# Moving edge-record scatters from an expert loop to the stage before it: 224 early ones become 280

## What was changed

One constant: 280 records instead of 224 are issued in the MLP's block. `PER_TILE` follows from it: (392 - 280) / 56 = 2 records in each tile of the expert loop instead of (392 - 224) / 56 = 3. The same 392 indirect DMAs are made, in the same order.

```diff
-        EDGES_EARLY = 224
+        EDGES_EARLY = 280
         PER_TILE = (T1 - EDGES_EARLY) // T2
         assert EDGES_EARLY + PER_TILE * T2 == T1
```

## The computation

```python
edge_index = jnp.stack([src, dst])
x = x + L0_gnn(layernorm(x), edge_index, ...)    # segment_sum over dst, then a 4-layer MLP with batch norm and elu
x = x + L0_ffn(layernorm(x)[None], ...)[0]       # 8 experts, top 2, H = 682:
#   h1 = einsum('nc,ehc->neh', flat, w1); h3 = einsum('nc,ehc->neh', flat, w3)
#   y = einsum('neh,ech->nec', silu(h1) * h3, w2); out = einsum('ne,nec->nc', gates, y)
x = x + L1_gnn(layernorm(x), ..., edge_index)    # attention over edges: segment_sum over src
x = x + L1_ffn(layernorm(x)[None], ...)[0]       # top-k tokens by a learned weight, gelu MLP
```

## Where the time went without the edit

| | |
|---|---|
| time, median of 3 runs | 2248.42 us (2247.02 to 2248.84) |
| profiled execution | 2247.02 us |
| its span in the profile | 2245.3 us |
| mean granted TensorE clock | 0.805 of full speed |
| TensorE matmul (PE) busy | 1834.9 us (82%) |
| VectorE (DVE) busy | 1380.3 us (61%) |
| GpSimd (POOL) busy | 1342.6 us (60%) |
| ScalarE (ACT) busy | 662.0 us (29%) |
| all 392 records, `rec_d<-rec,posd` at L596 | 391.4 us busy, 999 ns each, and 120.6 us of issue between them |
| 56 `fetch`, L1017 | 57.1 us busy, 1020 ns each |
| 56 `give`, L1026 | 90.2 us busy, 1611 ns each |

### Profiler output for the unedited kernel

One profiled execution on the slowest core, in us unless ns is written; L12 is line 12 of the kernel. 1 busy time (PEld: TensorE's weight loads), 2 busy tenths in 40 slices (PEclk: granted clock), 3 DMA queues, 4 the chain that ended last, 5 costly groups with the idle time before them and its releaser, 6 DMA issues. The chain is left out here.

```text
span 2245.3 us, 36739 instructions
## 1 busy us (share of the span) xinstructions
PE 1834.9 (82%) x9636; PEld 1309.9 (58%) x9637; DVE 1380.3 (61%) x3195; ACT 662.0 (29%) x1301; POOL 1342.6 (60%) x1358
## 2 busy tenths in 40 slices
PE   2899988888899797751999999848888888885788
PEld 2777767676344344651766666646666566653666
DVE  6776654444665785888333333347777777776666
ACT  4000000000454665535333333332111111112764
POOL 3777777774477775012677777717777777773000
PEclk8555555555899799855999999967898988996999
DMA  8333333332000302180122222251111111113002
GB/s 242 101 105 103 105 104 105 105 105 68 1 1 1 58 1 81 34 314 12 30 38 38 38 38 38 32 127 31 28 29 28 28 28 28 29 28 7 1 1 58
DMA packets 95354, 131.98 MB, mean 59 GB/s; under 512 B 34959, under 2 KB 66334, under 8 KB 95293
## 3 DMA queue, kind: packets, MB, share of 16 engines
q0 software_dynamic: 57312, 87.64, 17.9%
q1 hardware_dynamic: 37981, 43.65, 6.6%
HBM read 109.24 MB, written 21.96 MB: 58 GB/s over the span
## 5 line engine op out<-in xcount | busy, mean ns | idle before, releaser
L497 PE MATMUL psA<-oh,G 128*128 128x128 f32 x1568 | 441.5, 447 | 63.7 <-DMA G<-xn_d,gat_i 32.8
L1608 POOL DMA_INDIRECT g<-tab_d,recs x416 | 395.5, 951 | 161.4 <-issue 126.5
L596 POOL DMA_INDIRECT rec_d<-rec,posd x392 | 391.4, 999 | 163.1 <-issue 120.6
L312 POOL DMA_INDIRECT G<-xn_d,gat_i x392 | 377.2, 962 | 145.4 <-issue 137.3
L497 PEld LDWEIGHTS psA<-oh,G 128*128 128x128 f32 x1568 | 350.2, 312 | 155.0 <-issue 97.2
L1757 PE MATMUL psS<-vv,oh 128*125 128x260 f32 x832 | 290.0, 496 | 88.3 <-DVE acc L1689 88.3
L840 PE MATMUL psZ<-z,W 128*128 (+1 forms) x1344 | 264.1, 359 | 26.0 <-DVE z L739 26.0
L1757 PEld LDWEIGHTS psS<-vv,oh 128*125 128x125 f32 x832 | 160.3, 225 | 186.6 <-DVE acc L1689 160.3
L447 DVE TENSOR_TENSOR accT<-accT,psA 128x256 f32 x392 | 165.0, 421 | 166.7 <-PE psA L497 140.6
L642 ACT ACTIVATE z<-psZ,vec 128x500 f32 (+2 forms) x112 | 70.7, 633 | 639.2 <-PE psZ L833 529.3
L840 PEld LDWEIGHTS psZ<-z,W 128*128 128x128 f16 x1344 | 124.5, 98 | 165.7 <-issue 38.5
(11 more groups left out here) (318 smaller groups left out, 2464.1 us busy)
## 6 DMA issues: line engine op xcount, KB each, us to landing
raw<-in_L_ffn_w SPq DMA_DIRECT2D x16, 682.0 KB, 10.8
g<-tab_d,recs POOLq DMA_INDIRECT x416, 2.5
G<-xn_d,gat_i POOLq DMA_INDIRECT x392, 2.7
rec_d<-rec,posd POOLq DMA_INDIRECT x392, 2.1
raw<-in_L_ffn_w SPq DMA_DIRECT2D x16, 384.0 KB, 10.9
wst<-in_L_gnn_W SPq DMA_DIRECT2D x9, 512.0 KB, 6.6
x<-in_x SPq DMA_DIRECT2D x5, 560.0 KB
xn_d<-x SPq DMA_DIRECT2D x5, 560.0 KB
```

Of the source, the lines that this page charges most:

```text
L312: pool.indirect_dma_start(out=G[:, i, :], out_offset=None, in_=xn_d, in_offset=bass.IndirectOffsetOnAxis(ap=gat_i[:, t:t + 1], axis=0)).th ...
L497: last = nc.tensor.matmul(psA[i // 2][:, i % 2, h, :], G[:, i, 128 * h:128 * (h + 1)], oh[:, i, :], start=True, stop=True)
L596: pool.indirect_dma_start(out=rec_d.rearrange("p (t r) -> (p t) r", r=2), out_offset=bass.IndirectOffsetOnAxis(ap=posd[:, t:t + 1], axis=0 ...
L1608: pool.indirect_dma_start(out=g3[:, n % BODY, j, :], out_offset=None, in_=tab_d, in_offset=bass.IndirectOffsetOnAxis(ap=recs[:, t, 1:2], a ...
```

## Measured

Slower: a run takes 0.57% more time than it did.

The change made the kernel slower: 2258.97 us (median of 6, 2256.9 to 2265.33) against 2248.63 us before, a ratio of 1.0057 with a 95% interval of 1.0042 to 1.0073.

A forecast was written before the change was run, and what follows sets the result against it. GpSimd was taken to bound the expert loop before, TensorE after, and not the MLP block until the added records outlast its idle time. Terms: -18.2 - 1.5 + 12.3 = -7.4 us, so 2241 us, range 2235 to 2247 us.

The forecast's parts named there:

- a gain of 19.7 us in the expert block: Expert block: 18.2 us from the loop's results at 6.56 us a step, plus 1.5 us from GpSimd trailing the last result less.
- That the records would outlast the idle time, and hold up all engines: MLP block's end: 56 records at 1.327 us take 74.3 us against 62.01 us idle, so everything behind starts 12.3 us later.
- That TensorE would become the bound of the expert loop: Expert loop: one record less cuts GpSimd's tile from 7.01 to 5.74 us, leaving TensorE the bound at 6.56 us.
- That its tile takes 6.56 us: Expert loop: TensorE's first two results are 6.56 us apart; 55 steps at that take 360.8 instead of 379.0 us, gaining 18.2.
- That GpSimd would trail the last result less: End of the expert block: GpSimd no longer trails the last result, worth an estimated 1 to 2 us, summed as 1.5.
- The strongest way to the other side: Added records slowed to about 1.6 us each; MLP block ends 28 us late; with 19.7 us given back, 2257 us.

## Review

### Why the prediction was wrong

The forecast was 2241 us, 7.4 us faster: a loss of 12.3 us at the end of the MLP block against a gain of 19.7 us in the expert block. The kernel became about 10 us slower. **The main cause is GpSimd overrunning the MLP block's end.** With the 56 added records GpSimd's records took 79.6 us longer, and it needed 4.9 us more to end the block, where the other engines left it 62.0 us; all of them then waited. From the first record to the block's end the changed kernel took 22.4 us more. A kernel that had this lateness alone, with the expert loop's three records a tile kept, took 2269.1 us against 2246.5 us, 22.6 us more. The lighter loop and its end gave back only 9.5 us. So the forecast missed on both sides by the same amount, 10 us too little loss and 10 us too much gain.

**That the records would outlast the idle time, and hold up all engines: right, but undersized by 10.1 us.** Two terms were missed.

- 5.3 us: each of the 56 was priced at 1.327 us, the average of the first 224 records. They took 79.6 / 56 = 1.42 us. An average over a long block was applied to a stretch with other work beside it; the records of the kernel before ended at 884.84 us, ahead of the last layer's work, so its rows gave the rates beside earlier layers (1.27 to 1.43 us, taken over 28 records at a time) and not this one. Two things slowed the added records. Each line below is of the changed kernel's timeline:

```profile
888.17 0.97 POOL L596 DMA_INDIRECT rec_d<-rec,posd  x1 [3.65 <-issue]
...
906.10 0.66 DVE L731 SCALAR_TENSOR_TENSOR yb<-eb,yb 128x500 f32<-128x500 f32 x1
906.14 1.46 POOL L596 DMA_INDIRECT rec_d<-rec,posd  x1 [0.30 <-issue]
...
907.91 0.97 POOL L596 DMA_INDIRECT rec_d<-rec,posd  x1 [0.30 <-issue]
908.61 1.29 DVE L739 SCALAR_TENSOR_TENSOR z<-yb,z 128x500 f32 x2
909.18 0.97 POOL L596 DMA_INDIRECT rec_d<-rec,posd  x1 [0.30 <-issue]
...
910.42 0.66 DVE L731 SCALAR_TENSOR_TENSOR yb<-eb,yb 128x500 f32<-128x500 f32 x1
910.46 1.47 POOL L596 DMA_INDIRECT rec_d<-rec,posd  x1 [0.30 <-issue]
```

From the end of the 224th record the 56 took 80.2 us, against 71.1 us at the undisturbed 1.27 us each. Of these 9 us more, 3.35 us are a single pause ahead of the 226th record, 3.65 us instead of 0.30 us. A pause of 3.65 to 5.79 us stands ahead of the same record in each of the five kernels that issue more than 224 in this block. It falls beside the start of the loads of the experts' weights (from 882.8 us on); its cause is not shown. The other 5.6 us are slower records: in the last layer every third takes 1.47 us instead of 0.97 us, and three records with their issue take 4.32 us, the period of VectorE's work on one piece (906.10 to 910.42 us). With no record beside it, in the kernel before, VectorE's period was 4.27 us, so it seems to be VectorE that sets this pace and the records that fall in with it. From 944.65 us on, when VectorE had nearly finished, every record took 0.96 or 0.97 us. In the kernel with three records a tile kept it is two records of three that take 1.20 us each, beside other instructions of VectorE, and the sum is nearly the same, 5.5 us. The coupling is seen; by what VectorE holds the records up was not tried here. The Trainium skill's page "SBUF — State Buffer", section "Who interferes with whom", says that VectorE instructions with two inputs in SBUF contend with a GpSimd instruction that reads SBUF. The trace agrees in part: the slow records above stand beside L731, which is of that kind, but the record at 909.18 us took only 0.97 us beside L739, which is of that kind too.

- 4.9 us: GpSimd's last instruction was taken as the block's end. In the kernel before, 0.33 us lay between VectorE's last instruction and its first of the next block, and this was silently taken over to GpSimd. With GpSimd last, the next block started 4.88 us after its last record. With a wait for all records to land and a memset behind them, it started 4.89 us after the memset, so the landing is not what takes it. GpSimd's sequencer carries out a DRAIN at the end of the block. Its row in the kernel before and in the changed kernel (duration in ns, start in us):

```profile
L584 POOLq DRAIN  x1: 25355/25355/25355, 869.0 to 869.0; - x1
...
L584 POOLq DRAIN  x1: 19882/19882/19882, 948.2 to 948.2; - x1
```

In the changed kernel it ended at 948.2 + 19.9 = 968.1 us, 4.6 us behind the end of the last record at 963.44 us. In the kernel before it ended at 894.4 us, 9.5 us behind the last record, unseen in the time because it lay within the 62 us: that GpSimd needs time to end this block could be read ahead, though not that it would be 4.9 us. The Trainium skill's page "Perfetto Trace Analysis", section "DMA Instruction — SWDGE (GPSIMD)", warns that such an instruction's end in the profile is the end of writing descriptors and not of the transfer; that held here (1.25 us more to land), but does not account for the 4.9 us.

Together: 12.3 + 5.3 + 4.9 = 22.5 us, against 22.4 us measured.

**That TensorE would become the bound of the expert loop: right. That its tile takes 6.56 us: wrong, and worth 11.5 us.** The forecast took the step between the first two results for TensorE's pace and reckoned a gain of 18.2 us over 55 steps; it was 6.7 us. TensorE's loop turns every four tiles, and the step over a turn takes 7.7 us instead of 6.48 to 6.65 us, so that its pace is 6.82 us. With eight tiles to a turn the long step moved to every eighth tile. The forecast had also set GpSimd's 7.01 us against the mean of 6.89 us between results without asking why they differ: the four gathers in store let TensorE run ahead. The first 25 steps took 170.8 us before and 170.6 us after, so GpSimd held TensorE back only behind them, and 6.5 us of the gain lie in the last 30 steps. The kernel before showed both. Its fourth step, between the two results below, took 7.75 us. And in its row of the transposes TensorE waited for a gather this long in all, which bounds what a lighter GpSimd can give within the loop:

```profile
1096.60 0.47 ACT L1094 ACTIVATE yv<-psY,weight 128x256 f32<-128x256 f32 x1 [1.74 <-PE psY L1360]
...
1104.35 0.47 ACT L1094 ACTIVATE yv<-psY,weight 128x256 f32<-128x256 f32 x1 [1.83 <-PE psY L1360]
...
  DMA xs<-xn_d,from_i: 8.6, 15
```

**That GpSimd would trail the last result less: right**, 2.8 us and not the estimated 1.5 us. Its last `give` started 1.0 us behind the last result instead of 2.3 us, which is 1.3 us and within the estimate; the other 1.6 us came from what follows that `give`, where GpSimd's DRAIN took 3.8 us instead of 5.4 us, which the forecast had not in view.

With 252 early records instead of 280, and the third record of a tile kept in the first half of the loop, the kernel took 2237.7 us against 2247.1 us. So a gain of 9.4 us was there to be had, about half of the 19.7 us that the forecast set against the loss.

**The strongest way to the other side** was named as slower records, 1.6 us each, with a block end 28 us late. The direction was right and part of the mechanism; the measured 1.42 us alone, 17.6 us late, would not have made the kernel slower had the gain been the forecast 19.7 us. It was the sum of three terms of 5 to 12 us, all on the same side.

### What to carry to other kernels

When work moves onto an engine's idle time before a meeting of all engines, compare the end of that engine's work, with a margin for the work that will run beside it and for that engine's own time to end a block, against the end of the others, and do not take the block's average rate for it. Move only what fits (28 records did here, 56 did not). Read the pace of a loop over a whole turn of it, and bound the gain from relieving an engine by the waits of the next bound for it: here 8.6 us in 15 waits, not the difference of two paces times the number of steps. Idle time of the issuing engine is free only if nothing queued behind the new work is soon wanted, and if the engine beside it leaves it alone.

### What the runs showed of the hardware

- Ending a block on GpSimd took 4.88 or 4.89 us behind its last instruction in the four runs in which GpSimd was last, with the transfers landed or not; when VectorE ended the block last, its next instruction started about 0.3 us later. GpSimd's DRAIN takes most of it, and this is no constant: it ended 4.6 us behind the last of 280 records, 9.5 us behind the last of 224 and 2.3 us behind the last of 252. What decides this is not shown.
- Ahead of the 226th record of the MLP block GpSimd paused 3.65 to 5.79 us in five kernels alike, and ahead of the 114th 1.7 us in all seven, with no reason that the profile names.
- An indirect DMA's setup on GpSimd, else 0.96 us, took 19.43 us (1007.66 to 1027.09 us) in the kernel with records in the expert block's gaps, seen in one execution. VectorE ran TENSOR_TENSOR instructions back to back from 1007.47 to 1026.25 us, and the setup ended 0.84 us after them. Beside VectorE's weight splitting in the same kernel the records took 1.45 to 1.63 us.
- A turn of TensorE's loop with its register loads cost about 1.1 us over a plain tile, of which 0.84 us show as idle time before the next transposes. The branch took 0.22 us and the load of five registers 0.59 us, both as medians; the load of nine took 0.85 us.
